# Spreading the regrouping DMAs of the second attention phase over the positions, and moving its query and key projections

## The edit

The three parts of a unit's Q and K go out two DMAs at a position, by entries "S" in the timetable: at positions 0, 1, 3, 4, 5 and 6 of the unit before (for unit 1 at 2, 3, 4, 5, 6 and 8). Before, they went out three at a position: high parts two positions behind the projection, the middle and low parts three behind. Before each pair SyncE now waits until the scores of the position in front have been computed. The Q projections of units 2, 3 and 0 move from positions 20, 40 and 60 to 17, 38 and 58, and their K projections from 22, 42 and 62 to 20, 40 and 60; unit 1 keeps 0 and 2. In the head of the phase all six DMAs of a kind go out together.

```diff
+        SENDS = ((0, 0, 0), (0, 0, 1), (0, 0, 2), (0, 1, 3), (0, 1, 4), (1, 0, 2), (1, 0, 4), (1, 0, 5), (0, 2, 5),
+                 (1, 1, 0), (1, 1, 3), (1, 2, 1))
...
-                    for kind, bb, u, _ in table.started(region, pos, 2, "Q", "K"):
-                        regroup(b0 + bb, u, QK.index(kind), (0,))
-                    for kind, bb, u, _ in table.started(region, pos, 3, "Q", "K"):
-                        regroup(b0 + bb, u, QK.index(kind), (1, 2))
+                    if step is None and region is table.head:
+                        for kind, bb, u, _ in table.started(region, pos, 2, "Q", "K"):
+                            for a, c, slot in SENDS:
+                                if a == QK.index(kind):
+                                    regroup(b0 + bb, u, a, c, slot)
+                    for n, (_, bb, u, t) in enumerate(table.started(region, pos, 0, "S")):
+                        if n == 0:
+                            scores_seen(b0 + bs, SUB * s + i - 1)
+                        regroup(b0 + bb, u, *SENDS[t])
...
+            def scores_seen(b, c):
+
+                sp.wait_ge(scores_filled[c % 2].sem, scores_filled[c % 2].at(b, c // 2 + 1))
+
+            def regroup(b, u, a, c, slot):
+
+                made = (high_made, middle_made, lowest_made)[c]
+                sp.wait_ge(made.sem, made.at(b, 2 * u + a + 1))
+                first = HU if a else 0
+                sp.dma_start(stacks[slot * HD:(slot + 1) * HD, u % 2, first:first + HU, :], parted[:, a, c, :])\
+                  .then_inc(regrouped[a].sem, 16)
...
+SENT = (0, 0, 1, 1, 3, 3, 4, 4, 5, 5, 6, 6)
 PLAN_B = timed(
-    *[(20 * (u - 1) + j, kind, 0, u, 0) for u in range(1, 4) for kind, j in (("Q", 0), ("K", 2))],
+    (0, "Q", 0, 1, 0), (2, "K", 0, 1, 0),
+    *[(j, "S", 0, 1, n) for n, j in enumerate((2, 2, 3, 3, 4, 4, 5, 5, 6, 6, 8, 8))],
+    *[(20 * (u - 1) + j, "S", 0, u, n) for u in (2, 3) for n, j in enumerate(SENT)],
...
-    *[(60 + j, kind, 1, 0, 0) for kind, j in (("Q", 0), ("K", 2))],
+    (17, "Q", 0, 2, 0), (20, "K", 0, 2, 0), (38, "Q", 0, 3, 0), (40, "K", 0, 3, 0),
+    (58, "Q", 1, 0, 0), (60, "K", 1, 0, 0),
+    *[(60 + j, "S", 1, 0, n) for n, j in enumerate(SENT)],
```

More of the change, by code:

```diff
@@ L291, in names @@
         for pos in range(len(region[0])):
-            out += [(kind, u, t, 0) for kind, _, u, t in region[1].get(pos, []) if kind != "T"]
+            out += [(kind, u, t, 0) for kind, _, u, t in region[1].get(pos, []) if kind not in "TS"]
             out += [("T", u, t, p) for _, u, t, p in self.turned(region, pos)]
@@ L538, in attention @@
         OTHER_W = [max(head_at("P")) + 2 + 2 * f for f in range(KD)] if rope else [12, 13, 15, 16]
-        SLOTS = (((0, 1, 2), (3, 4), (5,)), ((2, 4, 5), (0, 3), (1,)))
+        SENDS = ((0, 0, 0), (0, 0, 1), (0, 0, 2), (0, 1, 3), (0, 1, 4), (1, 0, 2), (1, 0, 4), (1, 0, 5), (0, 2, 5),
+                 (1, 1, 0), (1, 1, 3), (1, 2, 1))
         FIRST = sum(len(ks) for ahead, ks in MAXIMA_AT if ahead == 2)
```

## The program it belongs to

```python
q = (x @ Wq.T + bq).reshape(b, l, h, hd).transpose(0, 2, 1, 3)
k = (x @ Wk.T + bk).reshape(b, l, h, hd).transpose(0, 2, 1, 3)
v = (x @ Wv.T + bv).reshape(b, l, h, hd).transpose(0, 2, 1, 3)
scores = jnp.einsum('bhqd,bhkd->bhqk', q, k) / math.sqrt(hd)
scores = jnp.where(causal, scores, -jnp.inf)
att = jax.nn.softmax(scores, axis=-1)
out = jnp.einsum('bhqk,bhkd->bhqd', att, v)
return out @ Wo.T + bo
```

## Baseline

| | before |
|---|---|
| time, median of 3 (us) | 1956.14 (1955.39 to 1958.18) |
| profiled execution's own time (us) | 1951.68 |
| its span (us) | 1949.9 |
| TensorE busy | 1658.7 us (85%) |
| VectorE, ScalarE, GpSimd busy | 1099.6, 861.1, 650.3 us |
| regrouping DMAs, from issue to landing | 192 of 128 KB, median 5.6 us |
| second attention, 1000 to 1560 us: TensorE busy, granted clock | 479.57 us, 0.92 |

### Profiler output for the unedited kernel

One profiled execution on the slowest core, in us unless ns is written; L12 is line 12 of the kernel. 1 busy time (PEld: TensorE's weight loads), 2 busy tenths in 40 slices (PEclk: granted clock), 3 DMA queues, 4 the chain that ended last, 5 costly groups with the idle time before them and its releaser, 6 DMA issues. The chain is left out here.

```text
span 1949.9 us, 31436 instructions
## 1 busy us (share of the span) xinstructions
PE 1658.7 (85%) x10544; PEld 1157.8 (59%) x10544; DVE 1099.6 (56%) x2394; ACT 861.1 (44%) x1514; POOL 650.3 (33%) x1926
## 2 busy tenths in 40 slices
PE   4888988989857999998288798798888857999997
PEld 4555655656535787786155475465555435777785
DVE  5777676676627654543555645644644527654543
ACT  3456555565524544532334433443443425454541
POOL 4455455454421221311224433433432412221211
PEclk8899999999997999999589898999889988999999
DMA  2000000001016311010534433633453226311010
GB/s 99 2 20 17 34 24 24 24 2 34 13 56 187 94 60 65 0 44 22 154 38 54 68 60 52 87 45 66 59 64 66 35 69 181 92 54 65 0 44 22
DMA packets 78118, 106.95 MB, mean 55 GB/s; under 512 B 13194, under 2 KB 49674, under 8 KB 77972
## 3 DMA queue, kind: packets, MB, share of 16 engines
q1 hardware_dynamic: 77972, 105.10, 24.1%
HBM read 62.34 MB, written 16.78 MB: 41 GB/s over the span
## 5 line engine op out<-in xcount | busy, mean ns | idle before, releaser
L247 PE MATMUL f_ring<-f_xt,f_codes 128*128 128x512 f32 (+1 forms) x1408 | 360.6, 399 | 6.6 <-DVEq L1539 5.5
L247 PEld LDWEIGHTS f_ring<-f_xt,f_codes 128*128 128x128 f32 (+1 forms) x1408 | 263.7, 188 | 76.0 <-DVEq L1539 6.2
L1397 POOL TENSOR_TENSOR f_ht<-f_work,f_ht 128x512 fp32r<-128x512 f32 (+1 forms) x88 | 114.6, 1306 | 472.9 <-ACT f_ht L1457 472.9
L834 ACT ACTIVATE ab_region<-ab_scores 128x512 f32<-128x512 f32 x320 | 181.0, 600 | 144.3 <-PE ab_scores L1122 144.2
L691 POOL TENSOR_SCALAR_AFFINE_SELECT ab_region<-ab_region 128x128 f32<-128x128 f32 x512 | 140.3, 298 | 240.5 <-ACT ab_region L834 240.2
L834 ACT ACTIVATE aa_region<-aa_scores 128x512 f32<-128x512 f32 x320 | 184.5, 599 | 81.3 <-PE aa_scores L1122 78.5
L1550 DVE TENSOR_TENSOR f_work<-f_ring,f_work 128x512 f32<-128x512 f32 (+1 forms) x176 | 120.6, 689 | 146.1 <-ACT f_work L1446 117.3
L1446 ACT ACTIVATE f_work<-f_ring,f_scales 128x512 f32<-128x512 f32 (+1 forms) x176 | 120.8, 686 | 171.7 <-PE f_ring L247 171.3
L1122 PE MATMUL ab_scores<-ab_stacks 99*128 99x512 bf16 (+3 forms) x512 | 135.4, 328 | 69.8 <-DMA ab_stacks<-ab_rowparts 66.8
L247 PE MATMUL f_ring<-f_dcodes,f_ht 128*128 128x512 f32 (+1 forms) x704 | 176.0, 404 | 10.3 <-DVE f_down_x L1520 9.3
L691 POOL TENSOR_SCALAR_AFFINE_SELECT aa_region<-aa_region 128x128 f32<-128x128 f32 x512 | 137.6, 299 | 88.5 <-ACT aa_region L834 88.0
(11 more groups left out here) (181 smaller groups left out, 2962.2 us busy)
## 6 DMA issues: line engine op xcount, KB each, us to landing
ab_stacks<-ab_parted SPq DMA_DIRECT2D x192, 128.0 KB, 5.6
f_x<-mid SPq DMA_DIRECT2D x32, 256.0 KB, 4.2
f_raw<-mid SPq DMA_DIRECT2D x32, 256.0 KB, 4.2
f_raw<-in_gate_q SPq DMA_DIRECT2D x10, 512.0 KB, 6.6
f_raw<-in_up_q SPq DMA_DIRECT2D x10, 512.0 KB, 4.9
f_raw<-in_down_q SPq DMA_DIRECT2D x10, 512.0 KB, 3.7
aa_x<-in_x SPq DMA_DIRECT2D x16, 256.0 KB, 2.8
aa_res<-in_x SPq DMA_DIRECT2D x16, 256.0 KB, 2.7
```

The costliest lines, as they stand in the source:

```text
L247: mm = pe.matmul(out, w, x, start=start and i == 0, stop=stop and i == len(pairs) - 1)
L834: act.activation(probs[:, s // 2 % 2, SUB * (s % 2) + i, :], scores[:, sbk, :], ACT.Exp, scale=0.25).then_inc(scores_freed[sbk].sem, 1)
L1397: pool.tensor_tensor(ht[0:r, LO, n, :], hid[0:r, n % 2, :], ht[0:r, HI, n, :].bitcast(F32), ALU.subtract).then_inc(hid_lo.sem, 1)
```

## Forecast, written ahead of the run

TensorE was taken to set the second attention's pace, with one large wait, for row maxima. Removing 36 to 40 us of it, clock returning 0 to 10, projections losing 0 to 4, summed to about 38 us: 1918 us, range 1896 to 1942.

## Measured

New time over old: 0.9964, so close to no change.

The changed kernel takes 1951.42 us (median of 6 runs, 1949.34 to 1955.10) beside 1957.16 us for the kernel before on the same chip: ratio 0.9964, 95% interval 0.9950 to 0.9978. It is faster by 5.7 us, a seventh of what was forecast.

What follows compares the result with a forecast made beforehand.

Steps and rivals of the forecast that it cites:

- The wait for the row maxima is what the change acts on, and its cause is the sends queued ahead: Second attention: TensorE's one large wait, 66.4 us in 23 waits; at one change, about 4 us of it are backlog.
- Four sends fewer make the small DMA land 3.5 to 4 us earlier at about 1 us a send: Change of unit: twelve regrouping DMAs and the small one landed over some 11 us; four fewer ahead shorten the backlog.
- So 2.5 to 3 us of the wait stay, and 36 to 40 us go: TensorE's row-maxima wait at a change, 6.4 us before; 9 to 10 of 16.8 us a sequence removed, over four sequences.
- The projections are moved, not cut: 0 to 4 us lost: TensorE keeps its work; Q at position 17 meets the output projections there, counted as 0 to 4 us lost.
- The forecast's way to the other side: Rival: holds stop early issue, maximum scores at position 10 wait as long as now; about 1964 us; slower given 0.07.
- the crowded places: Positions 17 and 58, which take moved Q projections; in the rival case they add 1 us each.
- Early issue is worth 2.4 us a wait: Change of unit: maxima ready at 1106.8, small DMA sent at 1109.2; with eight issues it could go at about 1106.8.
- The clock gives back 0 to 10 us: Granted clock behind the wait was 0.56 for 4 us, costing about 1.8 us; 0 to 10 us of the loss returns.
- The sum is about 38 us: Total gain forecast for the kernel, giving 1918 us; faster by over 0.2% given 0.85.

## Review

### Why the prediction was wrong

The forecast was 1918 us (1896 to 1942), a gain of 38 us; measured were 1951.42 beside 1957.16, a gain of 5.7 us.

**Main cause.** (A send is one of the twelve 128 KB regrouping DMAs of a unit, the small DMA is the one that brings a step's row maxima, and the third position is where SyncE issues it in each step.) The change consists of two parts that nearly cancel. Moving the projections with all twelve sends left behind the third position made the kernel 38.3 us slower (1994.95 beside 1956.69 us); putting four of the twelve sends ahead, which the moved projections make possible, took 43.5 us off again (1994.95 to 1951.42, two sets of runs; the eight late sends are also spread two at a position there, which by itself was worth nothing: 1959.25 beside 1956.69 us). The loss comes from a stretch that TensorE's work doesn't set. From a unit's first position to the first scores two steps later, the order is: one projection, the row maxima, then the sends at 1.0 us each through the DMA engines, then the small DMA that the scores wait for. Before, two projections stood in this stretch; taking one away left it as long as it was (6.7 us longer over 11 changes, with the sends late), because the wait for the sends grew in its place. The same projection, put into the step in front, where TensorE hardly waits (1.1 us in two waits at the change of unit read here), cost 31.5 us there, 2.9 us each.

- *The wait for the row maxima is what the change acts on, and its cause is the sends queued ahead.* Right: with two more sends in front of the third position, six in all, the kernel took 1924.34 us.
- *Four sends fewer make the small DMA land 3.5 to 4 us earlier at about 1 us a send.* Right: 15.7 us from the third position's issue to the landing became 12.0, and eight sends drained in 8 us at 130 GB/s.
- *So 2.5 to 3 us of the wait stay, and 36 to 40 us go.* Wrong for the wait: about 5 us stayed, and the waits fell by 22.6 us. The sum set the earlier landing against TensorE's old time of arrival. TensorE came to its wait 2.2 us sooner (7.1 us behind the third position's issue, 9.3 before), since the K projection no longer ran behind that position. With K put back there, the longest wait was 2.5 us; the kernel took 1939.87 us. The two steps in front of the waited-for scores did become 39.9 us shorter over the 11 changes, by less waiting and by the projection that left them. That this is the forecast's figure is in part luck: three of the 11 changes had waits of 1.9 to 3.0 us only, and got as much shorter as the others.
- *The projections are moved, not cut: 0 to 4 us lost.* This is the step that failed. In the changed kernel the step that took the Q projection grew by 31.1 us over the 11 changes, 2.8 us each, nearly the 3 us that the projection runs, and the step behind the wait by 4.8 us (why is not shown): 35.9 us, which all but cancel the 39.9 us. Work moved out of a stretch that ends in a wait for DMA, into one that has no such wait, is an addition; with all sends left late the kernel was 38.3 us slower. The forecast's way to the other side named the crowded places, with 1 us each.
- *Early issue is worth 2.4 us a wait.* This was read from one change of unit. In six of the eight long waits before, SyncE issued the small DMA less than 1 us after its data were there.
- *The clock gives back 0 to 10 us.* It gave nothing back: at the change of unit read here the granted clock behind the wait was 0.50 for 4 us after the change (0.56 before), which is half speed, 1.2 GHz, throughout, with TensorE idle for 4.9 us in front. Over the whole phase TensorE was busy at half clock for 63 us, beside 60 before; the mean granted clock rose (1000 to 1560 us: 0.92 to 0.94) since TensorE's idle time at half clock fell, from 32 to 12 us. With six sends ahead TensorE was busy at half clock for 39 us, and behind the 2.4 us wait at the same change the clock stayed at 1.00.
- *The sum is about 38 us.* That is the waits alone; with the middle of the two small terms it comes to 41 us, a difference that decides nothing here.
- *The other side: the holds on the scores (SyncE waits, before each pair of sends, for the scores of the position in front) keep the last sends late.* They didn't: with all but a unit's first hold removed, the ratio was 0.9950, beside 0.9964. The eight late sends stood behind the third position's small DMA in SyncE's order, while the DMA engines were all but empty for 3 us (share 0.03), behind the four early sends and the K projection.

### What to carry to other kernels

Before work is moved on the busiest engine, ask for both places what ends the stretch there: where a DMA queue does, removing work frees nothing, and where the engine itself does, adding it costs nearly in full (2.8 of 3 us here). Count the queue as a chain of its own, from first send to last landing at its measured rate (here 1.0 us for 128 KB), and look for windows in which it stands empty; with 3 us of that at a change of unit, two more sends ahead at each of the 11 changes were worth 27 us here, part of it through the clock, against the 5.7 of the whole change. A size read from one instance of a repeated pattern should be checked on two or three others.

### What was not expected of the hardware

- These sends, each 128 KB from one place of SBUF to another, moved at 129 to 130 GB/s with the DMA engines' share at 0.83 to 0.88, while loads in other phases of the same kernel reached 187 GB/s over a whole slice of 49 us. Whether the shape of the sends (128 packets of 1 KB into 16 partitions) is what limits them was not tried.
- What a short wait does to the clock isn't told by its length alone: behind a wait of 2.38 us in the run with six sends ahead the granted clock was 1.00, behind one of 2.52 us in the run with K put back 0.50 (windows at the same change of unit: 1112 to 1116 and 1116 to 1120). Within the run with six sends ahead it was 0.55 behind a wait of 2.62 us (1337 to 1341) and 1.00 behind one of 2.64 us (1406 to 1410).
